# A decoder layer on eight cores: key copies cut in two, an output projection cut into eight parts, and a context product as three fp32r products

## The chip, the cores and the metric

The kernel runs on all 8 cores of one Trainium2 chip (two dies, cores 0 to 3 and 4 to 7). Each core works on one sequence of the batch with all the weights; nothing passes between cores. A run's time is that of the slowest core, in microseconds (us) on the device.

## The reference

One pre-norm decoder layer, per sequence with x of 256 x 256 and a context of 1601 x 256:

```python
x = x + attn(layernorm(x))              # 16 heads of 128, 4 key/value heads, window 64
x = x + xattn(layernorm(x), ctx)        # below
x = x + ffn(layernorm(x))               # 8 experts of 256, top 2, every expert computed

def xattn(x, context):                  # 16 heads of 16
    ctx_img, ctx_txt = context[:, :257], context[:, 257:]        # 257 and 1344 rows
    q     = rms_norm(x @ q_w.T + q_b) * norm_q_w
    k     = rms_norm(ctx_txt @ k_w.T + k_b) * norm_k_w;  v     = ctx_txt @ v_w.T + v_b
    k_img = rms_norm(ctx_img @ k_img_w.T + k_img_b) * norm_k_img_w; v_img = ctx_img @ v_img_w.T + v_img_b
    return (attention(q, k, v) + attention(q, k_img, v_img)) @ o_w.T + o_b
```

## The kernel before

Every engine walks the same list, `SCHEDULE`, made by `schedule()`, and takes the events that are its own. An event's place in the list is therefore its place in each engine's order; engines meet at semaphores. Products go to the eight PSUM banks, handed out by `bank_uses()` from the table `BANKS`, one row for each of three stretches of the list.

**The front.** The 1601 context rows are 13 tiles of 128 in seven chunks (`CHUNKS`). For a chunk, `ct` transposes the rows on PE (L657) and ACT copies the result to `ctxT` (L857); for each tile, `kv` multiplies it by the joined key and value weights `xkv_w`, 512 columns wide, in fp32 (L667), and DVE adds the biases (L1046, L1047). Between these stand, by the list `FRONT`, the products of the self-attention: `xt` (the transpose of the normed x, L583), `ak` for keys and values and `aq` for queries (`project`, L559), `vt` (L603). The chunk after next is transposed right behind the last product of a chunk. The third chunk, `ct 2`, needs the third load of context rows (`load_text(4, MIX)`, L472, one semaphore for six tiles).

**The keys.** The key path then runs beside the self-attention: sums of squares on ACT (L864), their inverse root on POOL (`kr`, L1208), scaling on DVE (`sc`, L1056), transpose on PE (`kt`, L678), and the split of each key into three bf16 parts in `kp` (ACT L875 and L882, DVE L1070, POOL `kp` L1246). When all seven chunks are split, SP issues `krow` (two rows that name the kind of a key, L523) and `kd`: for each of the four head groups g, seven copies (`PARTS`) of 64 rows from `kp` into 16 partitions of `KS` (L530). One copy carries all 1601 keys. `KS` lies over the weights and tiles of the front, so the copies wait until those are read.

**The stretch ahead of the cross-attention.** The self-attention's eight steps are `s` (scores, L612 and L620; DVE row maximum L1016), `e` (exponential, ACT L844), `n` (norm, DVE L1023), `t` (transpose, L627; ACT copy L853), `v` (L637) and `vc` (DVE copy to `OT`, L1031). `o t` projects a tile of 128 rows of x (L647) over 16 heads, in four parts of four heads. Behind `o 0` comes a chain for the first tile: `X` plus the projection (DVE L1037), layer norm (`x1`, `xa`), `xT` (L684), `q` (L691, DVE L1086), its inverse root on POOL, `qr` (DVE L1097 to L1104: the query in three bf16 parts, counted by `q_parts`), `qc` (ACT L900), `qx` (L698, ACT L905). Then `mx`: 16 products (4 heads x 4 ranges of keys, L708), of each of which DVE takes the row maximum (L1109); `mred` (L1114) and `mpost` (L715) put the maxima into the query. Between the `mx` stand the four parts of `o 1`.

**The cross-attention** is 8 phases (4 head groups x 2 tiles) of 7 steps: `st` (scores, L731), exponential (ACT L918), `pv` (L749), with the next phase's `mx` between. The maxima of phase g need the key copies of group g. Beside it POOL splits the experts' weights into two fp32r halves (`ws`: L1265, L1271), each expert after its load (`wd`, L543); the first load waits for all key copies. Last comes the feed-forward part, whose products are sums of three fp32r products, high x high, high x low and low x high (`product`, L554).

Of the kernel before, what the change touches and what calls it, by code (L numbers as in the profile page):

```python
# [28 lines left out]
F32 = mybir.dt.float32  # L29
# [3 lines left out]
ALU = mybir.AluOpType  # L33
# [45 lines left out]
NCH = len(CHUNKS)  # L79
NORM_BATCHES = [(0, 6), (6, 13)]  # L80
# [53 lines left out]
FRONT = [(("ak", 0), 0), (("ak", 1), 1), (("aq", 0), 1), (("aq", 1), 1), (("ak", 2), 1), (("ak", 3), 2), (("vt", 0), 1), (("vt", 1), 0),  # L134
# [3 lines left out]
class Context:  # L138
# [4 lines left out]
    def __init__(self):  # L143
# [3 lines left out]
        self.after += [(13, g) for g in ([("kr", 1), ("kp", 2)], [], [("sc", 3)], [("kt", 3), ("sc", 4)],  # L147
# [4 lines left out]
    def product(self):  # L152

        t = self.made
        self.made += 1
        j, i = chunk_of(t)
        last = t + 1 == CHUNKS[j][1]
        return [("kv", t)] + self.squares(t) + ([("ct", j + 2)] if last and j + 2 < NCH else [])

# [13 lines left out]
def schedule():  # L173

    context = Context()
    ev = [("ln",), ("ct", 0)] + context.product() + [("xt",), ("ct", 1)]
# [62 lines left out]
    for e in range(1, E - 1):  # L239
# [11 lines left out]
         MISC1 | {"v": (4,), "o": (5,), "s": (0, 1), "t": (2, 3), "mx": (0, 1, 2, 3)},  # L251
# [26 lines left out]
def decoder_layer(nc, a, out):  # L278
    ctx = ExitStack()
    with ctx:  # L280
# [46 lines left out]
        with ExitStack() as sa:  # L327
# [24 lines left out]
            PT = sb("PT", [P, 2, 512], stack=sa)  # L352
            OT = sb("OT", [P, HQ, S], stack=sa)
# [7 lines left out]
            kindf = OT[0:2, :, :].rearrange("p h n -> p (h n)")[:, 0:NKEY]  # L361
# [44 lines left out]
        exp_first = sem("exp_first")  # L406
        ctx_loaded = [sem(f"ctx_loaded{i}") for i in range(4)]
# [53 lines left out]
        def _(sp):  # L461
# [19 lines left out]

            load_text(0, 2, ctx_loaded[0])
# [31 lines left out]
            for e in SCHEDULE:  # L514
                kind_, arg = e[0], e[1:]
                if kind_ == "krow":
# [3 lines left out]
                    wait_all_read(sp, [("ak", k) for k in range(2)])  # L520
                    sp.wait_ge(k_split, NCH)
                    for half in range(2):
                        sp.dma_start(KS[half][KROWS:XROWS, :, :, :].rearrange("p g h n -> p (g h) n"),  # L523
                                     kind.unsqueeze(1).to_broadcast([2, NH // 2, NKEY])).then_inc(kind_rows, 16)
                elif kind_ == "kd":

                    g = arg[0]
                    half, r = divmod(g, 2)
                    for i, (pk, _) in enumerate(PARTS):
                        sp.dma_start(KS[half][XD * i:XD * (i + 1), r, :, :], kp[64 * r:64 * r + 64, pk, half, :]).then_inc(ks_loaded[g], 16)  # L530
# [3 lines left out]
                elif kind_ == "wd":  # L534
                    ex = arg[0]
                    if ex == 0:
                        wait_read(sp, "o", NT - 1)
                        for g in range(NG):
                            sp.wait_ge(ks_loaded[g], 16 * NPART)
# [10 lines left out]
        def _(pe):  # L550
# [13 lines left out]
            for e in SCHEDULE:  # L564
# [75 lines left out]
                elif kind_ == "o":  # L640
# [3 lines left out]
                    if part % 2 == 0:  # L644
                        wait_all_read(pe, [("v", 4 * t + 2 * k + part // 2) for k in range(2)])
# [670 lines left out]
```

## Time and profile before

| | us |
|---|---|
| median of the timed runs | 265.84 (lowest 265.64) |
| the profiled execution | 266.39 |
| its span, slowest core (core 4) | 264.6 |
| spans of the eight cores | 259.1 to 264.6 |
| PE busy on core 4 | 237.5 (90% of the span) |
| DVE, ACT, POOL busy on core 4 | 153.4, 129.1, 68.7 |

A span runs from a core's first to its last instruction; the execution is 1.8 us longer than the slowest span. Times in views are counted from the start of the span. A line of a timeline has the start, the length, the engine, the source line, the operation with the tiles it writes and reads, and how often it stands there in a row; in brackets, the idle time ahead of it and what ended that. Matmuls are pipelined, so what a group costs is read from one group's start to the next one's.

### The profile page before, as it was taken

The numbers are of one execution on the slowest core, as the hardware profiler recorded it, in microseconds if no ns is written. First come the engines' busy times: TensorE is split into PE (matmuls) and PEld (weight loads), VectorE is DVE, ScalarE is ACT, GpSimd is POOL, SyncE is SP. The second block draws the span as 40 slices with busy tenths as digits, with TensorE's granted clock in tenths as the row PEclk, the third lists the DMA queues.
The fourth block names the chain that finished last, engine by engine and source line by source line (L and its number), as shares of the span: only waits on it lengthen the run. The fifth ranks groups of instructions, "written<-read, shape, count | busy, mean of one in ns | idle before, by whom it ended". The sixth has DMA issues, their size and how long they took to land.

```text
span 264.6 us, 5729 instructions; the slowest of 8 cores (259.1 to 264.6 us)
## 1 busy us (share of the span) xinstructions
PE 237.5 (90%) x2312; PEld 173.4 (66%) x2312; DVE 153.4 (58%) x359; ACT 129.1 (49%) x255; POOL 68.7 (26%) x101
## 2 busy tenths in 40 slices
PE   1589999998889985888969999999999999999995
PEld 1167656467778863655646676666666655999995
DVE  0433238543878256389748877888888014276445
ACT  3022421375895344015644877757666851664230
POOL 6000230035042040003032991002749100019200
PEclk9999999999999999799986999999999999999999
DMA  6899891000000599999947254000033400000001
GB/s 147 216 345 254 223 264 52 1 1 0 2 0 1 105 122 121 123 121 124 128 67 229 83 159 123 2 2 0 6 119 117 126 4 0 0 2 0 2 0 40
DMA packets 18720, 22.71 MB, mean 86 GB/s; under 512 B 2339, under 2 KB 15332, under 8 KB 18694
## 3 DMA queue, kind: packets, MB, share of 16 engines
q1 hardware_dynamic: 18694, 22.35, 39.6%
q8 instruction: 18, 0.29, 0.5%
q14 instruction: 8, 0.07, 0.1%
HBM read 16.24 MB, written 0.26 MB: 62 GB/s over the span
## 4 chain that ended last, share of the span: by engine, by line
PE 74%; DVE 12%; issue 4%; ACT 3%; DMA 3%; POOL 1%; SPq 1%; DVEq 0%; ACTq 0%
PE psum L554 13%; PE psum L749 12%; PE psum L708 9%; PE psum L731 8%; PE psum L667 7%; PE psum L559 7%; PE psum L647 4%; DVE xmax L1109 4%; DMA X<-in_x 3%; PE psum L578 3%; PE psum L637 2%; DVE ks_wq L1070 2%; PE psum L627 1%; ACT PX L918 1%; DVE PA L1023 1%
## 5 line engine op out<-in xcount | busy, mean ns | idle before, releaser
L1109 DVE TENSOR_REDUCE xmax<-psum 128x1 f32<-128x448 f32 (+1 forms) x128 | 68.5, 570 | 22.4 <-PE psum L708 21.6
L918 ACT ACTIVATE PX<-psum 128x1024 f32<-128x1024 f32 (+1 forms) x56 | 53.7, 962 | 25.7 <-PE psum L731 25.1
L1271 POOL TENSOR_TENSOR w3p<-w,w3p 128x512 fp32r<-128x512 f32 (+1 forms) x30 | 31.8, 1096 | 29.6 <-ACT w3p L936 29.2
L749 PE MATMUL psum<-PX,Vc 128*17 128x128 f32 (+1 forms) x896 | 36.7, 281 | 3.1 <-issue 2.1
L667 PE MATMUL psum<-ks_made 128*128 128x512 f32 (+2 forms) x56 | 26.5, 632 | 4.1 <-DMA ks_made<-in_wT_v 3.6
L749 PEld LDWEIGHTS psum<-PX,Vc 128*17 128x17 f32 (+1 forms) x896 | 20.3, 98 | 14.5 <-issue 10.3
L554 PE MATMUL psum<-XT,w3p 128*128 128x256 f32 x192 | 24.2, 283 | 0.3 <-issue 0.3
L554 PEld LDWEIGHTS psum<-XT,w3p 128*128 128x128 f32 x192 | 23.4, 191 | 0.8 <-issue 0.8
L708 PE MATMUL psum<-ks_wq,QS 112*128 112x448 bf16 x64 | 20.8, 355 | 0.1
L708 PE MATMUL psum<-ks_made,QS 112*128 112x448 bf16 x64 | 18.4, 338 | 1.6 <-ACT QS L905 0.8
L559 PE MATMUL psum<-XT,ks_wq 128*128 128x256 f32 x80 | 18.7, 380 | 0.0
L559 PEld LDWEIGHTS psum<-XT,ks_wq 128*128 128x128 f32 x80 | 15.0, 190 | 5.4 <-issue 3.5
L667 PEld LDWEIGHTS psum<-ks_made 128*128 128x128 f32 (+2 forms) x56 | 9.5, 188 | 12.2 <-issue 10.9
L647 PE MATMUL psum<-wo,OT 128*128 128x256 f32 x64 | 16.1, 403 | 1.3 <-DVE OT L1031 1.3
L731 PE MATMUL psum<-QS,ks_made 114*128 114x128 bf16 (+1 forms) x208 | 17.1, 226 | 0.0
L731 PEld LDWEIGHTS psum<-QS,ks_made 114*128 114x128 bf16 (+1 forms) x208 | 14.8, 103 | 3.2 <-issue 0.9
L731 PE MATMUL psum<-QS,ks_wq 114*128 114x128 bf16 (+1 forms) x208 | 16.3, 219 | 0.0
L1246 POOL TENSOR_TENSOR kp<-ks_wq,kp 128x512 bf16<-128x512 f32 (+2 forms) x7 | 7.7, 1096 | 31.6 <-ACT kp L882 31.6
L731 PEld LDWEIGHTS psum<-QS,ks_wq 114*128 114x128 bf16 (+1 forms) x208 | 13.3, 99 | 3.1 <-issue 1.5
L1207 POOL TENSOR_SCALAR pool_newton_v<-meanvar 128x1 f32<-128x1 f32 x3 | 0.9, 297 | 54.8 <-DVE meanvar L1077 31.2
L647 PEld LDWEIGHTS psum<-wo,OT 128*128 128x128 f32 x64 | 12.6, 205 | 3.6 <-issue 1.8
L1046 DVE TENSOR_TENSOR ctxk<-psum,ks_made 128x256 f32<-128x256 f32 (+2 forms) x14 | 5.9, 421 | 14.3 <-PE psum L667 14.0
(156 smaller groups left out, 354.1 us busy)
## 6 DMA issues: line engine op xcount, KB each, us to landing
ks_made<-kp SPq DMA_DIRECT2D x14, 200.1 KB, 9.9
ks_wq<-kp SPq DMA_DIRECT2D x14, 200.1 KB, 21.8
ks_wq<-in_L_attn_Wq SPq DMA_DIRECT2D x4, 512.0 KB, 9.9
wo<-in_L_attn_Wo SPq DMA_DIRECT2D x1, 2048.0 KB, 15.5
w<-in_L_ffn_Wg SPq DMA_DIRECT2D x8, 256.0 KB, 2.8
w<-in_L_ffn_Wu SPq DMA_DIRECT2D x8, 256.0 KB, 3.1
w<-in_L_ffn_Wd SPq DMA_DIRECT2D x8, 256.0 KB, 4.1
ctxk<-in_ctx SPq DMA_DIRECT2D x1, 768.0 KB, 10.9
```

What stands on the lines that cost most here:

```text
L554: mm = pe.matmul(dst, stationary(s_), moving(m_), start=first and k == 0, stop=last and k == 2)
L559: mm = pe.matmul(dst, w[:, f, head * HD:(head + 1) * HD], XT[:, f, :], start=(f == 0), stop=(f == FT - 1))
L578: pe.matmul(bank[b], identb[:, :], identb[:, :].unsqueeze(1).to_broadcast([P, 4, P]), start=True, stop=True)
L647: mm = pe.matmul(dst[:, 0:D], OT[:, h, t * P:(t + 1) * P], wo[:, h, :], start=(h == 0), stop=(h == HQ - 1))
L667: mm = pe.matmul(dst[r0:r1, :], ctxT[:, j % 2, f, i0 * P + r0:i0 * P + r1], xkv_w[i][:, f, :], start=(f == 0), stop=(f == FT - 1))
L708: pe.matmul(dst[:, 0:kn], QS[0:KROWS, g, h, qt * P:(qt + 1) * P], KS[g // 2][0:KROWS, g % 2, h, k0:k0 + kn], start=True, stop=True).then_i ...
L731: mm = pe.matmul(psum[0:kn, b + k, h * P:(h + 1) * P], KS[g // 2][0:XROWS, g % 2, h, t * P:t * P + kn], QS[0:XROWS, g, h, qt * P:(qt + 1) ...
L749: mm = pe.matmul(OBv[32 * h:32 * h + VW, v // (MIX + 1), (g % 2) * P:(g % 2 + 1) * P], Vc[0:kn, v, GH * g + h, :], PX[0:kn, s % XP_RING, k ...
L918: act.activation(PX[0:kn, s % XP_RING, 0:nt, :], psum[0:kn, b:b + nt, :], ACT.Exp, scale=float(XD) ** -0.5).then_inc(done, 1)
L1109: dve.tensor_reduce(xmax[:, ph, h, w, i:i + 1], src[:, 0:MAX_CHUNKS[c][1]], X_AXIS, ALU.max).then_inc(done, 1)
L1246: pool.tensor_tensor(kp[:, 2, :, k0:k1], kw[:, j % KW_RING, :, 0:k1 - k0], kp[:, 1, :, k0:k1], ALU.subtract).then_inc(k_split, 1)
L1271: ins = pool.tensor_tensor(w3p[ex][:, 1, j, f, :], w3[:, ex % W_RAW, j, f, :], w3p[ex][:, 0, j, f, :].bitcast(F32), ALU.subtract)
```

## The change

- **Order of the front.** Tile 1's product moves up behind tile 0's, ahead of `xt`. Then come `ak 0`, `ct 1` and `ct 2`; the rest of `FRONT` is as it was.
- **Text tiles 2 to 9** (chunks 1 to 4, `SPLIT`): ACT writes the transposed rows as fp32r (high half), DVE subtracts it from the bank to get the low half, and only then the bank is free. `xs` makes the high half of the text weights on ACT, POOL the low half. `kv` of these eight tiles is `product` for each of the two row blocks: six fp32r products of 512 columns.
- **Early copies** (`ka`, behind `kr 1` and `kp 2`): once the front's tiles are read and three chunks are split, SP issues one kind row and, for groups 0 to 2, the copies of keys 0 to 767. The late copies carry keys 768 to 1600 for these groups and all keys for group 3. Waits on a group's copies count both.
- **The stretch.** `o` is cut into eight parts of two heads; the self-attention's last steps all stand within `o 0` or right behind it, and the parts of `o 1` stand between groups of three or four `mx`. `xT`, `q` and `qx` have one bank (6), `v` two (4 and 7).
- **POOL's first weight split** waits until the second tile's query parts are made (`q_parts`).
- `kindf` moves from `OT` to `QS`; the new halves lie where `OT` lies.

```diff
+SPLIT = range(1, 5)
+KEARLY = 3
-FRONT = [(("ak", 0), 0), (("ak", 1), 1), (("aq", 0), 1), (("aq", 1), 1), ...
+FRONT = [(("ak", 1), 0), (("aq", 0), 1), (("aq", 1), 1), ...
-        self.after += [(13, g) for g in ([("kr", 1), ("kp", 2)], [], [("sc", 3)], [("kt", 3), ("sc", 4)],
+        self.after += [(13, g) for g in ([("kr", 1), ("kp", 2), ("ka",)], [], [("sc", 3)], [("kt", 3), ("sc", 4)],
...
-    ev = [("ln",), ("ct", 0)] + context.product() + [("xt",), ("ct", 1)]
+    two = context.product() + context.product(ahead=False)
+    ev = [("ln",), ("ct", 0)] + [e for e in two if e[0] == "kv"] + [("xs",), ("xt",)] + [e for e in two if e[0] == "sq"]
+    ev += [("ak", 0), ("ct", 1), ("ct", 2)]
...
-    ev += [("n", 4), ("v", 3), ("vc", 3), ("s", 6), ("e", 5), ("o", 0, 0), ("n", 5), ("e", 6), ("o", 0, 1), ("t", 4), ("n", 6),
-           ("o", 0, 2), ("o", 0, 3), ("x1", 0), ("xa", 0), ("v", 4), ("t", 5), ("xT", 0), ("vc", 4), ("s", 7), ("q", 0), ("qsq", 0),
-           ("v", 5), ("t", 6), ("vc", 5), ("e", 7), ("v", 6), ("vc", 6), ("qr", 0)] + [("qc", 0, i) for i in range(len(QSLOT))]
-    ev += [("o", 1, 0), ("qx", 0, 0), ("n", 7)] + some(4) + [("t", 7), ("o", 1, 1)] + some(4) + [("v", 7), ("vc", 7), ("qx", 0, 1)] + some(4)
-    ev += [("o", 1, 2)] + some(len(early))
-    ev += [("mred", 0), ("o", 1, 3), ("mpost", 0)] + maxima(1)[:EARLY] + [("x1", 1), ("xa", 1), ("wd", 0), ("wd", 1), ("wrd",)]
+    ev += [("n", 4), ("v", 3), ("vc", 3), ("s", 6), ("e", 5), ("o", 0, 0), ("o", 0, 1), ("n", 5), ("e", 6), ("s", 7), ("o", 0, 2), ("o", 0, 3),
+           ("t", 4), ("n", 6), ("e", 7), ("o", 0, 4), ("o", 0, 5), ("n", 7), ("o", 0, 6), ("o", 0, 7), ("x1", 0), ("xa", 0), ("t", 5), ("v", 4),
+           ("vc", 4), ("xT", 0), ("t", 6), ("q", 0), ("qsq", 0), ("v", 5), ("vc", 5), ("t", 7), ("v", 6), ("vc", 6), ("v", 7), ("qr", 0)]
+    ev += [("qc", 0, i) for i in range(len(QSLOT))] + [("vc", 7), ("o", 1, 0), ("o", 1, 1), ("qx", 0, 0), ("o", 1, 2)] + some(4) + [("o", 1, 3)]
+    ev += some(3) + [("o", 1, 4)] + some(3) + [("qx", 0, 1), ("o", 1, 5)] + some(3) + [("o", 1, 6)] + some(len(early))
+    ev += [("mred", 0), ("o", 1, 7), ("mpost", 0)] + maxima(1)[:EARLY] + [("x1", 1), ("xa", 1), ("wd", 0), ("wd", 1), ("wrd",)]
...
-         MISC1 | {"v": (4,), "o": (5,), "s": (0, 1), "t": (2, 3), "mx": (0, 1, 2, 3)},
+         dict.fromkeys(("xT", "q", "qx"), (6,)) | {"v": (4, 7), "o": (5,), "s": (0, 1), "t": (2, 3), "mx": (0, 1, 2, 3)},
...
+                if kind_ == "ka":
+                    sp.wait_ge(const_ready, 1)
                     sp.wait_ge(kind_cast, 1)
                     wait_all_read(sp, [("kv", t) for t in range(KT_TILES)])
                     wait_all_read(sp, [("ak", k) for k in range(2)])
+                    wait_all_read(sp, [("aq", k) for k in range(HQ // 2)])
+                    sp.wait_ge(k_split, KEARLY)
+                    kind_row(0)
+                    for g in range(NG - 1):
+                        key_copies(g, 0, chunk_keys(KEARLY)[0])
...
+                    if t == CHUNKS[SPLIT[0]][0]:
+                        pe.wait_ge(xkv_lo, 1)
+                    for f in range(FT if j in SPLIT else 0):
+                        mm = product(dst, lambda p: ctx_hl[:, j % 2, p, f, i0 * P:(i0 + 1) * P], lambda p: xkv_hl[:, p, f, :], f == 0, f == FT - 1)
...
+                    if arg[0] in SPLIT:
+                        act.activation(ctx_hl[:, arg[0] % 2, 0, :, :], src_f, ACT.Copy).then_inc(ctx_hi, 1)
...
+                elif kind_ == "ct" and arg[0] in SPLIT:
+                    j = arg[0]
+                    dve.wait_ge(ctx_hi, j - SPLIT[0] + 1)
+                    dve.tensor_tensor(ctx_hl[:, j % 2, 1, :, :], src.rearrange("p (f n) -> p f n", f=FT), ctx_hl[:, j % 2, 0, :, :].bitcast(F32),
+                                      ALU.subtract).then_inc(done, 1)
...
+            pool.wait_ge(xkv_hi, 1)
+            pool.tensor_tensor(xkv_hl[:, 1, :, :], xkv_w[0], xkv_hl[:, 0, :, :].bitcast(F32), ALU.subtract).then_inc(xkv_lo, 1)
...
                     ex = arg[0]
+                    if ex == 0:
+                        pool.wait_ge(q_parts, 3 * NT)
```

## Rows read from the trace of the kernel before

**Rows 1.** Cores: span and mean granted TensorE clock.
```profile
core 1: 264.4 us, clock 0.981
...
core 4: 264.6 us, clock 0.981
```

**Rows 2.** Windows, core 4: stretch, length, busy us (instructions) by engine, PEclk, DMA share, GB/s.
```profile
14.00:64.00 50.00, 49.31 (x195) 33.07 (x196) 19.84 (x48) 18.68 (x50) 8.78 (x17) 1.00 0.51 145
64.00:84.00 20.00, 16.25 (x118) 14.20 (x117) 16.21 (x42) 15.51 (x64) 5.61 (x8) 1.00 0.00 1
...
104.00:112.00 8.00, 6.14 (x24) 4.60 (x25) 3.13 (x7) 0.69 (x2) 0.00 (x0) 0.79 1.04 121
...
132.00:145.00 13.00, 10.91 (x136) 6.69 (x136) 8.08 (x18) 6.48 (x10) 3.09 (x8) 0.74 0.67 154
```

**Rows 3.** Timeline, core 4, PE in the front from the first context product.
```profile
8.41 3.75 PE L667 MATMUL psum<-ks_made 128*128 128x512 f32 x4 [3.61 <-DMA ks_made<-in_wT_v]
13.97 1.11 PE L583 MATMUL psum<-ident,ks_made 128*128 128x128 f32 x4 [1.82 <-DVE ks_made L988]
...
20.30 0.60 PE L657 MATMUL psum<-ident,ctxk 128*128 128x128 f32 x4
...
22.46 1.88 PE L667 MATMUL psum<-ks_made 128*128 128x512 f32 x4
24.18 1.89 PE L559 MATMUL psum<-XT,ks_wq 128*128 128x256 f32 x8
```

**Rows 4.** Timeline of PE, core 1: the third transpose in the same front.
```profile
21.72 0.85 PE L657 MATMUL psum<-ident,ctxk 128*128 128x128 f32 x4 [3.50 <-DMA ctxk<-in_ctx]
22.37 3.40 PE L559 MATMUL psum<-XT,ks_made 128*128 128x256 f32 x8
```

**Rows 5.** Timeline, core 4, the stretch ahead of the cross-attention.
```profile
84.13 1.05 PE L620 MATMUL psum<-KT,QT 128*128 128x128 f32 x8
...
85.02 3.62 PE L647 MATMUL psum<-wo,OT 128*128 128x256 f32 x16
...
92.57 0.42 DVE L1037 TENSOR_TENSOR X<-X,psum 128x256 f32<-128x256 f32 x1 [3.93 <-PE psum L647]
...
100.42 0.48 DVE L1097 SCALAR_TENSOR_TENSOR qraw<-qraw,q_rstd,norm_q 128x256 f32<-128x256 f32 x1
...
104.63 2.02 DVE L1109 TENSOR_REDUCE xmax<-psum 128x1 f32<-128x448 f32 x4 [1.35 <-PE psum L708]
...
107.61 3.05 PE L647 MATMUL psum<-wo,OT 128*128 128x256 f32 x8
...
118.00 0.18 DVE L1114 TENSOR_REDUCE qparts<-xmax 128x8 bf16<-128x24 f32 x1
...
119.60 0.61 PE L731 MATMUL psum<-QS,ks_made 114*128 114x128 bf16 x8
```

**Rows 6.** Timeline of PE, core 1: the stretch's first and last group.
```profile
88.13 1.24 PE L647 MATMUL psum<-wo,OT 128*128 128x256 f32 x5
...
123.78 0.61 PE L731 MATMUL psum<-QS,ks_made 114*128 114x128 bf16 x8
```

**Rows 7.** Timeline of PE, core 4: a gap within one group of products.
```profile
137.84 1.04 PE L749 MATMUL psum<-PX,Vc 128*17 128x128 f32 x12 [2.09 <-issue]
```

**Rows 8.** Timeline, core 4: SP's third context load, and how long such loads took to land.
```profile
6.70 0.63 SPq L472 DMA_DIRECT2D ctxk<-in_ctx  x1
...
DMA to landing us min/median/max: 2.7/7.2/10.9
```

**Rows 9.** The chain of work that ended last, core 4: start, length, its fp32r part.
```profile
225.49 33.16 PE psum L554 x276
```

**Rows 10.** Timeline, core 4: the third key split, the first copies, the first expert load.
```profile
64.58 1.13 POOL L1246 TENSOR_TENSOR kp<-ks_wq,kp 128x512 bf16<-128x512 f32 x1
...
85.87 14.58 SPq L530 DMA_DIRECT2D ks_made<-kp  x14
...
136.94 0.40 SPq L543 DMA_DIRECT2D w<-in_L_ffn_Wg  x1
```

**Rows 11.** Costliest groups: busy, mean ns of one | idle time before, what ended it.
```profile
L1271 POOL TENSOR_TENSOR w3p<-w,w3p 128x512 fp32r<-128x512 f32 (+1 forms) x30 | 31.8, 1096 | 29.6 <-ACT w3p L936 29.2
```

More of the change, by code:

```diff
@@ L150, in __init__, with product @@
                                          [("kp", 6), ("krow",)] + [("kd", g) for g in range(NG)])]
-    def product(self):
+    def product(self, ahead=True):
         t = self.made
@@ L157, in product @@
         last = t + 1 == CHUNKS[j][1]
-        return [("kv", t)] + self.squares(t) + ([("ct", j + 2)] if last and j + 2 < NCH else [])
+        return [("kv", t)] + self.squares(t) + ([("ct", j + 2)] if ahead and last and j + 2 < NCH else [])
     def squares(self, until):
@@ L352, in decoder_layer @@
             PT = sb("PT", [P, 2, 512], stack=sa)
+            with ExitStack() as sk:
+                xkv_hl = sb("xkv_hl", [P, 2, FT, 2 * D], F32R, stack=sk)
+                ctx_hl = sb("ctx_hl", [P, 2, 2, FT, S], F32R, stack=sk)
             OT = sb("OT", [P, HQ, S], stack=sa)
@@ L480, in load_kv_bias, with kind_row, key_copies @@
                 sp.dma_start(xkv_b[i][:, D:2 * D], a[f"L0_xattn_v{s}_b"].partition_broadcast(P)).then_inc(load_kvb[i], 16)
+            def kind_row(half):
+                sp.dma_start(KS[half][KROWS:XROWS, :, :, :].rearrange("p g h n -> p (g h) n"),
+                             kind.unsqueeze(1).to_broadcast([2, NH // 2, NKEY])).then_inc(kind_rows, 16)
+            def key_copies(g, k0, k1):
+                half, r = divmod(g, 2)
+                for i, (pk, _) in enumerate(PARTS):
+                    sp.dma_start(KS[half][XD * i:XD * (i + 1), r, :, k0:k1], kp[64 * r:64 * r + 64, pk, half, k0:k1]).then_inc(ks_loaded[g], 16)
             load_text(0, 2, ctx_loaded[0])
@@ L520, in _ @@
                     wait_all_read(sp, [("ak", k) for k in range(2)])
+                    wait_all_read(sp, [("aq", k) for k in range(HQ // 2)])
[3 more added lines that the diff above has]
+                        key_copies(g, 0, chunk_keys(KEARLY)[0])
+                elif kind_ == "krow":
                     sp.wait_ge(k_split, NCH)
-                    for half in range(2):
-                        sp.dma_start(KS[half][KROWS:XROWS, :, :, :].rearrange("p g h n -> p (g h) n"),
-                                     kind.unsqueeze(1).to_broadcast([2, NH // 2, NKEY])).then_inc(kind_rows, 16)
+                    kind_row(1)
                 elif kind_ == "kd":
[L527 to L530, printed above, removed]
+                    key_copies(arg[0], chunk_keys(KEARLY)[0] if arg[0] < NG - 1 else 0, NKEY)
                 elif kind_ == "wrd":
@@ L643, in _ @@
                         pe.wait_ge(load_o, 16)
-                    if part % 2 == 0:
-                        wait_all_read(pe, [("v", 4 * t + 2 * k + part // 2) for k in range(2)])
-                    for h in range(4 * part, 4 * part + 4):
+                    if part % 4 == 0:
+                        wait_all_read(pe, [("v", 4 * t + 2 * k + part // 4) for k in range(2)])
+                    for h in range(2 * part, 2 * part + 2):
                         mm = pe.matmul(dst[:, 0:D], OT[:, h, t * P:(t + 1) * P], wo[:, h, :], start=(h == 0), stop=(h == HQ - 1))
-                    if part == 3:
+                    if part == 7:
                         mm.then_inc(done, 1)
@@ L664, in _ @@
                         pe.wait_ge(load_xkv[i], 32)
-                    for i, r0, r1 in kinds_of(t):
+                    if t == CHUNKS[SPLIT[0]][0]:
+                        pe.wait_ge(xkv_lo, 1)
+                    for f in range(FT if j in SPLIT else 0):
+                        mm = product(dst, lambda p: ctx_hl[:, j % 2, p, f, i0 * P:(i0 + 1) * P], lambda p: xkv_hl[:, p, f, :], f == 0, f == FT - 1)
+                    for i, r0, r1 in kinds_of(t) if j not in SPLIT else ():
                         for f in range(FT):
@@ L856, in _ @@
                     wait_full(act, *e)
-                    act.activation(ctxT[:, arg[0] % 2, :, 0:k1 - k0], src_f[:, :, 0:k1 - k0], ACT.Copy).then_inc(done, 1)
+                    if arg[0] in SPLIT:
+                        act.activation(ctx_hl[:, arg[0] % 2, 0, :, :], src_f, ACT.Copy).then_inc(ctx_hi, 1)
+                    else:
+                        act.activation(ctxT[:, arg[0] % 2, :, 0:k1 - k0], src_f[:, :, 0:k1 - k0], ACT.Copy).then_inc(done, 1)
+                elif kind_ == "xs":
+                    act.wait_ge(load_xkv[0], 32)
+                    act.activation(xkv_hl[:, 0, :, :], xkv_w[0], ACT.Copy).then_inc(xkv_hi, 1)
                 elif kind_ == "sq":
@@ L1031, in _ @@
                     dve.tensor_copy(OT[:, 8 * j:8 * j + 8, blk * WIN:(blk + 1) * WIN], src.rearrange("p (h n) -> p h n", h=8)).then_inc(done, 1)
-                elif kind_ == "o" and arg[1] == 3:
+                elif kind_ == "o" and arg[1] == 7:
                     t = arg[0]
```

10 lines of the change are left out of this document (5 added, 5 removed).

## The prediction

> **What bounds the kernel now.** I read the cores first: the slowest two end within 0.2 us of each other, core 4 at 264.6 and core 1 at 264.4 [rows 1], and they lose time in different places, so each part below is worked out for both. The windows by stage come next [rows 2]. In the front (14 to 64) PE is busy 49.31 of 50 us: only less PE work, or work moved ahead of it, shortens it. In 64 to 84 the key path and the softmax on DVE and ACT set the pace, and the DMA engines stand idle. In 104 to 112 PE is granted 0.79 of its clock, and in 132 to 145 0.74: it falls to 1.2 GHz for part of each, behind a stretch in which PE idled.
>
> The timelines say why. On core 4 the first context product starts at 8.41, the transpose of x at 13.97 waits for DVE with 1.82 us idle before it, and the third context transpose runs at 20.30 with no wait [rows 3]. On core 1 that transpose waits 3.50 us for its load and starts at 21.72; the product behind it then takes 3.40 us, half speed, against 1.89 on core 4 [rows 3, 4]. In the stretch ahead of the cross-attention the first score step starts at 119.60, 34.6 us after the first output projection at 85.02 [rows 5]; on core 1 it takes 35.7 us, 88.13 to 123.78 [rows 6]. In it DVE takes four maxima in 2.02 us, but the sixteen take from 104.63 to 118.00, since PE feeds them four at a time with projections between, and those run at half clock (eight in 3.05 us; sixteen took 3.62) [rows 5]. From the first score step to the end core 4 needs 145.0 us (264.6 - 119.6) and core 1 140.6 (264.4 - 123.8) [rows 1, 5, 6]: the 4.4 between them is core 4's gap of 2.09 us inside a group of products that waited for nothing the profile shows [rows 7] and the half clock behind it. That gap ends at 137.84, just after the last key copy: the expert loads that wait for all copies start at 136.94 [rows 10].
>
> **The change part by part.**
>
> *The context product.* Today a text tile costs 1.72 us (22.46 to the next group at 24.18) for four fp32 records of 512 columns [rows 3], 0.43 each. An fp32r product of 256 columns takes 0.120 us (33.16 us for 276 [rows 9]), stalls included. Six products of 512 columns then cost at most 6 x 0.24 = 1.44 us a tile. The other bound is the fp32 record as two passes of 512 columns, 0.215 each: 1.29. I take 1.29, because 0.120 holds the weight load beside a short stream and a stream of 512 covers it better: 0.43 saved on each of eight tiles, 3.4 us; at 1.44 it is 2.2.
>
> New work for it: four subtractions on DVE (a maximum over 448 columns takes 0.51 [rows 5], so about 0.6 each, an estimate), in a front where DVE is busy 19.84 of 50 us [rows 2]; a chunk is transposed one chunk ahead, and that cover hides ACT and DVE in a row. Without it a tile would wait some 1.2 us. Queued behind DVE's wait for ACT's high half are the bias additions of the next tile, which come a product later. ACT's pass over the weights has the 5 us between the weights' landing at 8.41 and the transpose at 13.97 [rows 3]; POOL's pass is 1024 columns, two of its 1.1 us [rows 11], done long before tile 2. Both: nothing. Their cover is the third context load, below.
>
> *The order of the front.* Tile 1's product moves into PE's time before 13.97; the second and third transposes follow `ak 0`. On core 4 the load of the third was issued at 6.70 and took the longest of these, 10.9 [rows 8]: landed at 17.6. PE gets there between 17.4 and 18.9: from 13.97 a transpose 0.4, its copy by ACT 0.85 (estimate), `ak 0` 1.7 (eight records of half the width), a transpose 0.4, and up to 1.5 more if tile 1's product ahead of them still runs at half speed. So the transpose moves from 20.30 to 18.3 in the middle, 2.0 us saved. On core 1 the load lands at 21.7 [rows 4], PE waits for it as now, and nothing is saved: everything hoisted ahead of it is hidden in the wait. I take zero for the late core, between 0 and 2.7 for all.
>
> *The stretch.* Same products, new order; DVE's chain counts. `s 7` (1.1 us, 84.13 to 85.02 and the mask product ahead of it [rows 5]) now stands inside `o 0`, and it writes the bank that `e 6` must first empty, about 0.8 us of wait (estimate): the addition to X moves from 92.57 to about 94.8. From there to the first query part was 7.85 us (to 100.42); with `s 7` and the copies of `v` moved out of its way I take 6.8: 101.6. Query parts to the first maximum, 4.2 as now (100.42 to 104.63): 105.8. Then the sixteen maxima run back to back, 4 x 2.02 = 8.1, because the parts of `o 1` (0.87 at full clock) fit between groups of three: 113.9 against 118.00. With 1.6 to the first score step (118.00 to 119.60) that is 115.5: 4.1 saved on core 4, whose stretch becomes 30.5 us. On core 1 it is 35.7 - 30.5 = 5.2. The estimates leave it between 2 and 6.
>
> *The early copies.* Row by row: 28 copies of 64 rows x 3202 bytes are 205 KB each, 5.74 MB; at the 121 GB/s that the DMA engines move when full [rows 2] that is 47 us, and from 85.87 to 136.94 they took 51 [rows 10]. The change issues 21 copies of 98 KB from the third split on, whose end at 65.7 [rows 10] is 20 us ahead of the late ones, in a stretch with idle DMA engines: 2.06 MB, 17 us. Late ones: 3.67 MB, 30 us. So the keys are all there at about 116 instead of 137, before the products of the cross-attention become dense. By that core 4's gap goes, and its tail becomes core 1's 140.6: 4.4 saved on core 4, nothing on core 1. SP's new waits cost nothing, since it has no other work there; queued behind them are the late copies and the expert loads, which come 20 us later.
>
> The 121 GB/s I read as a limit by bytes. The Trainium skill (SBUF — State Buffer, Door 1: The DMA port swizzle) has the bandwidth set by how many ports the partitions reach, with 104 GB/s for 16 partitions at 1 MiB, which agrees with copies into 16 partitions. The same skill speaks against the cut (DMA: Bandwidth & Descriptors, Rules for kernel authors): many small transfers should be made one, each paying a fixed part; by its 2 us, 21 more copies would add 42 us to the keys, if nothing overlapped, and the sum would go the way of the last rival below. The rows leave room for 0.13 us a copy: 51.1 / 28 = 1.82 us each, of which 1.69 are bytes.
>
> *The hold on POOL* costs nothing: its weight splits have 29.2 us of idle time ahead of the last ones [rows 11]. What is queued behind it, the next splits and loads, shares that cover.
>
> **The sum.** Core 1: 264.4 - 3.4 - 0 - 5.2 - 0 = 255.8. Core 4: 264.6 - 3.4 - 2.0 - 4.1 - 4.4 = 250.7. The late core sets the time. The profiled execution was 1.8 longer than its span (266.39), so 257.6; the median of the runs shown, 265.84, is 0.5 below that execution, which I leave out.
>
> **The rivals.**
>
> *No core is late.* If the third load lands by 18 on all cores, the slowest is like core 4: 250.7 + 1.8 = 252.5. For it: only the wait of rows 4 makes core 1 what it is. Against: loads of eight cores share the memory in every run.
>
> *The half clock falls again in the stretch.* PE has only the products between DVE's maxima there; at 1.2 GHz five parts of `o 1` and the sixteen products of the maxima, 7.3 us at full speed, become 14.6 and set the pace in DVE's place. That gives all of the 5.2 back: 262.8. For it: the clock fell at this place on core 4 [rows 2]. Against: PE's gaps are shorter in the new order.
>
> *The gap of 2.09 moves to the late core*, since DMA traffic now also fills 65 to 84: with its half clock 4.4, 262.0. Against: PE issues few instructions there.
>
> *The copies cost by the piece* (the slower side). If a half copy took the 1.82 us of a whole one, 49 would take 89 us. On core 1 they would start at 65.4 (65.7 + 3.1 - 3.4), and group 1, the 35th, lands at 129; three of its maxima stand ahead of the first score step, due at 115.2. So 13.9 us late: 271.5. It is slower than before from 1.67 us a copy up, and harmless below 1.42. Against: 0.13 us of fixed cost.
>
> **Chances.** Late core, as summed: 0.57, by itself 254 to 260.5 (split product 2.2 to 3.4, stretch 2 to 6). No late core 0.18; half clock 0.14; gap moved 0.05; copies by the piece 0.04; 0.02 for what I don't see. The likeliest gives 257.6. The range 251 to 263.5 holds the first four. Two per cent, about what a measurement of this kernel tells from no change, is 5.3 us: below 260.5 is faster. That is the first two cases, 0.75; the next two are the same; the last is split, so 0.22 the same and 0.03 slower.
>
> **What would show it.** Right: eight tiles of six records at about 0.215; the third transpose waiting for its load on some core; the maxima without gaps between; the first score step about 30.5 us behind the first projection; the first expert load some 20 us earlier; 140.6 from the first score step to the end on all cores. Wrong: fp32r records near 0.43, which would cost 6.9 instead of saving 3.4; group 0's copies ending DVE's or PE's wait; a granted clock below 1 in the stretch; a new gap in the tail.

## The result, and the profile after

The changed kernel took 257.3 us in the median, against 257.6 predicted: 0.967 of the kernel before, 95% interval 0.961 to 0.9725. That lies in the range, on the faster side. Its profiled execution took 255.72 us, 2.5 more than the span of its slowest core.

The cores come first, as in [rows 1]: span and mean granted TensorE clock.

```profile
core 3: 252.9 us, clock 1.000
core 4: 252.5 us, clock 1.000
core 5: 253.2 us, clock 1.000
...
core 7: 251.8 us, clock 0.998
```

The eight cores, which lay between 259 and 265 before, now end within 1.5 us of each other at full clock. In two further executions the slowest core ended at 254.7 and 254.5.

The front on core 5, as in [rows 3]: PE's timeline (start, length, operation, idle time before it and what ended it).

```profile
7.45 5.65 PE L690 MATMUL psum<-ks_made 128*128 128x512 f32 x8 [2.33 <-DMA ks_made<-in_wT_v]
13.69 0.66 PE L602 MATMUL psum<-ident,ks_made 128*128 128x128 f32 x4 [0.58 <-DVE ks_made L1017]
...
19.73 0.63 PE L676 MATMUL psum<-ident,ctxk 128*128 128x128 f32 x4 [2.27 <-DMA ctxk<-in_ctx]
...
21.74 1.74 PE L573 MATMUL psum<-xkv_hl,ctx_hl 128*128 128x512 f32 x6
23.32 1.89 PE L578 MATMUL psum<-XT,ks_wq 128*128 128x256 f32 x8
24.86 1.73 PE L573 MATMUL psum<-xkv_hl,ctx_hl 128*128 128x512 f32 x6
```

The same view of core 7:

```profile
17.78 1.05 PE L676 MATMUL psum<-ident,ctxk 128*128 128x128 f32 x8
...
80.63 1.89 PE L666 MATMUL psum<-wo,OT 128*128 128x256 f32 x8
```

On core 7 the second and third context transposes run as one group of eight without a wait; on core 5 the third waits 2.27 us for its load, as core 1 did in [rows 4], though now the half clock does not follow. Cores 3, 4 and 5 wait there (1.32, 0.38 and 2.27 us), the other five do not, and these three are the ones that end last. A split tile and the projection behind it take 3.12 us (21.74 to 24.86), against 3.45 on core 4 before (22.46, in [rows 3], to the next tile at 25.91). More than half of that gain stands in the projection's own distance to the next group: 1.54 us (23.32 to 24.86) against 1.73.

The stretch on core 5, timeline of PE, DVE and SP in order of time, answers to [rows 5]:

```profile
63.78 9.75 SPq L497 DMA_DIRECT2D ks_made<-kp  x14
...
82.10 10.15 SPq L497 DMA_DIRECT2D ks_made<-kp  x14
...
82.15 1.89 PE L666 MATMUL psum<-wo,OT 128*128 128x256 f32 x8
...
91.84 0.42 DVE L1066 TENSOR_TENSOR X<-X,psum 128x256 f32<-128x256 f32 x1 [0.52 <-PE psum L666]
...
98.73 0.48 DVE L1131 SCALAR_TENSOR_TENSOR qraw<-qraw,q_rstd,norm_q 128x256 f32<-128x256 f32 x1 [0.28 <-POOL q_rstd L1246]
...
102.96 7.79 DVE L1143 TENSOR_REDUCE xmax<-psum 128x1 f32<-128x448 f32 x16 [1.56 <-PE psum L731]
...
112.48 0.61 PE L754 MATMUL psum<-QS,ks_made 114*128 114x128 bf16 x8
...
112.57 0.40 SPq L562 DMA_DIRECT2D w<-in_L_ffn_Wg  x1
```

The sixteen maxima are one group of 7.79 us. The first score step stands 30.3 us behind the first projection (82.15 to 112.48), on all eight cores. All keys are there when it starts: the first expert load, which waits for them, follows at 112.57, against 136.94 in [rows 10]. From the first score step to the end every core takes 140.6 to 141.0 us.

### The profile page after: what moved, and what is told of

Its sections match the earlier page's. It is cut to its first block, busy times and chain, and to the rows that moved or that the text cites. A ratio compares the mean times of both kernels' runs of the same rounds, so it can differ in the third digit from the quotient of the medians.

```text
span 252.9 us, 5790 instructions; the slowest of 8 cores (251.7 to 253.2 us)
## 1 busy us (share of the span) xinstructions
PE 229.2 (91%) x2328; PEld 172.1 (68%) x2328; DVE 157.1 (62%) x363; ACT 130.2 (51%) x256; POOL 70.9 (28%) x102
## 4 chain that ended last, share of the span: by engine, by line
PE 68%; DVE 15%; DMA 5%; ACT 4%; issue 4%; SPq 2%; POOL 2%; DVEq 0%; ACTq 0%
PE psum L573 18%; PE psum L772 11%; PE psum L731 8%; PE psum L754 8%; PE psum L578 6%; DVE xmax L1143 5%; DMA ctxk<-in_ctx 5%; PE psum L597 3%; PE psum L666 2%; PE psum L690 2%; DVE ks_wq L1104 2%; DVE PA L1052 1%; ACT PX L947 1%; PE psum L646 1%; PE psum L656 1%
## 5 line engine op out<-in xcount | busy, mean ns | idle before, releaser
L1143 DVE TENSOR_REDUCE xmax<-psum 128x1 f32<-128x448 f32 (+1 forms) x128 | 67.7, 569 | 14.0 <-PE psum L731 13.4
L772 PE MATMUL psum<-PX,Vc 128*17 128x128 f32 (+1 forms) x896 | 35.2, 275 | 1.0 <-ACT Osb L953 0.7
L772 PEld LDWEIGHTS psum<-PX,Vc 128*17 128x17 f32 (+1 forms) x896 | 19.7, 96 | 11.6 <-issue 7.5
L731 PE MATMUL psum<-ks_wq,QS 112*128 112x448 bf16 x64 | 19.9, 339 | 1.1 <-DVE xmax L1143 0.9
L754 PE MATMUL psum<-QS,ks_made 114*128 114x128 bf16 (+1 forms) x208 | 16.2, 219 | 0.0
L754 PEld LDWEIGHTS psum<-QS,ks_made 114*128 114x128 bf16 (+1 forms) x208 | 14.0, 99 | 2.7
L690 PE MATMUL psum<-ks_made 128*128 128x512 f32 (+2 forms) x24 | 11.8, 709 | 2.7 <-DMA ks_made<-in_wT_v 2.6
L1211 DVE TENSOR_TENSOR hf<-silu,psum 128x512 f32<-128x512 f32 x8 | 5.5, 689 | 13.9 <-ACT silu L975 13.9
L573 PE MATMUL psum<-xkv_hl,ctx_hl 128*128 128x512 f32 x48 | 13.6, 419 | 0.4 <-DVE Vc L1081 0.4
L573 PE MATMUL psum<-w3p,hT 128*128 128x256 f32 x96 | 12.7, 283 | 0.2 <-DVE hT L1215 0.2
```

What stands on the lines that cost most here:

```text
L573: mm = pe.matmul(dst, stationary(s_), moving(m_), start=first and k == 0, stop=last and k == 2)
L690: mm = pe.matmul(dst[r0:r1, :], ctxT[:, j % 2, f, i0 * P + r0:i0 * P + r1], xkv_w[i][:, f, :], start=(f == 0), stop=(f == FT - 1))
L731: pe.matmul(dst[:, 0:kn], QS[0:KROWS, g, h, qt * P:(qt + 1) * P], KS[g // 2][0:KROWS, g % 2, h, k0:k0 + kn], start=True, stop=True).then_i ...
L754: mm = pe.matmul(psum[0:kn, b + k, h * P:(h + 1) * P], KS[g // 2][0:XROWS, g % 2, h, t * P:t * P + kn], QS[0:XROWS, g, h, qt * P:(qt + 1) ...
L772: mm = pe.matmul(OBv[32 * h:32 * h + VW, v // (MIX + 1), (g % 2) * P:(g % 2 + 1) * P], Vc[0:kn, v, GH * g + h, :], PX[0:kn, s % XP_RING, k ...
L1143: dve.tensor_reduce(xmax[:, ph, h, w, i:i + 1], src[:, 0:MAX_CHUNKS[c][1]], X_AXIS, ALU.max).then_inc(done, 1)
```

## Experiments

They ran on several chips; a ratio is always against the kernel before on the same chip. A difference between cores or stretches is read inside one execution, since the late load moves the total by a few microseconds from one execution to the next.

### fp32_tiles: the split product taken back

```diff
-SPLIT = range(1, 5)
+SPLIT = ()
-                    if t == CHUNKS[SPLIT[0]][0]:
+                    if SPLIT and t == CHUNKS[SPLIT[0]][0]:
```

> The changed kernel with the eight text tiles' context product put back to four fp32 records a tile; all else stays, the two passes over the weights too (their result is not read). Theory one (the fp32r tile is worth what the spacings of the trace say): from the third context transpose to the first record of the image tile takes 28.6 us as before the change instead of 26.3, every core ends 2.3 us later, about 259.6 us in all. As the prediction sized it (0.43 a tile, eight tiles): 3.4 us, 260.7. Rival: the late third context load sets the front, so the core that waits for it loses 2.3 all the same, since the eight tiles stand behind that wait; a gain of nothing (257.3) would say that another engine than TensorE paced those tiles.

Median 258.06 us, 0.9675 (0.9515 to 0.9836). PE's timeline of core 7, which waits for no load in either kernel:

```profile
17.74 1.09 PE L676 MATMUL psum<-ident,ctxk 128*128 128x128 f32 x8
...
20.39 1.88 PE L690 MATMUL psum<-ks_made 128*128 128x512 f32 x4
22.11 1.89 PE L578 MATMUL psum<-XT,ks_wq 128*128 128x256 f32 x8
...
82.95 1.89 PE L666 MATMUL psum<-wo,OT 128*128 128x256 f32 x8
```

From that pair of transposes to the first projection it takes 65.21 us (17.74 to 82.95); with the split product 62.85 (17.78 to 80.63). The product saves 2.4 us, 0.3 a tile, not 3.4. The totals can't show this: they differ by 0.8, since how late the load is differs too.

### third_load_first: the load that only some cores wait for

```diff
+            load_text(4, 6, ctx_loaded[2])
             load_heads(wq, "L0_attn_Wq", 0, 4, load_q[0])
-            load_text(4, MIX, ctx_loaded[2])
+            load_text(6, MIX, ctx_loaded[4])
...
-                    pe.wait_ge(ctx_loaded[(0, 1, 2, 2, 2, 3, 3)[j]], 64 if j >= 5 else 16)
+                    pe.wait_ge(ctx_loaded[(0, 1, 2, 4, 4, 3, 3)[j]], 64 if j >= 5 else 16)
```

> The changed kernel with the third context load cut in two: tiles 4 and 5, which the third context transpose reads, are issued ahead of the first quarter of the query weights, tiles 6 to 9 behind it. Theory one (a core whose third load is late sets the time): the transpose waits on no core and starts at 17.3 to 18.2 on all, the slowest core ends at about 252 instead of 253.2 to 254.7, and the median comes to 254.5 to 255, about 0.958 of the kernel before. Rival one: the query weights are then late instead, the first query projection (21.8 to 23.3 us) or the fourth context transpose (24.9 to 26.4) waits by the same 1 to 3 us, 257.3. Rival two: what differs between cores lies elsewhere, 257.3 and the spread of the cores' ends stays.

Median 255.0 us, 0.955 (0.9455 to 0.9645). Its cores, the fastest and the slowest:

```profile
core 3: 251.5 us, clock 1.000
core 4: 252.4 us, clock 1.000
```

In the profiled execution no core waits at the third transpose, none waits for the query weights in its place, and the spread of the ends falls from 1.5 to 0.9 us. The slowest core ends at 252.4 to 253.2 in its four executions, where the changed kernel's ends at 253.2, 254.5 and 254.7. Together with the three waiting cores that ended last in the changed kernel, this shows that the late core sets the time there; for the executions without a trace it is inferred.

### old_stretch: the order of the stretch taken back

```diff
+    ev += [("n", 4), ("v", 3), ("vc", 3), ("s", 6), ("e", 5)] + two(0, 0) + [("n", 5), ("e", 6)] + two(0, 1) + [("t", 4), ("n", 6)]
+    ev += two(0, 2) + two(0, 3) + [("x1", 0), ("xa", 0), ("v", 4), ("t", 5), ("xT", 0), ("vc", 4), ("s", 7), ("q", 0), ("qsq", 0),
...
-         dict.fromkeys(("xT", "q", "qx"), (6,)) | {"v": (4, 7), "o": (5,), "s": (0, 1), "t": (2, 3), "mx": (0, 1, 2, 3)},
+         MISC1 | {"v": (4,), "o": (5,), "s": (0, 1), "t": (2, 3), "mx": (0, 1, 2, 3)},
```

Here `two(t, k)` stands for the two eighths of the old quarter `k`; the rest of the order is that of the kernel before.

> The changed kernel with the order of the stretch ahead of the cross-attention, and its banks, as before the change; split products, front and early copies stay. Theory one (the prediction's): from the first output projection to the first score step takes 34.6 us again instead of 30.4, with half clock in it; about 261.4 us in all. Rival one: the old stretch was long only because the key copies ran beside it and TensorE's clock fell for that; then with part of the copies gone it takes about 32.5 (full clock takes 2 us off), 259.4. Rival two: the order gave nothing, 257.3.

Median 263.36 us, 0.9849 (0.9706 to 0.9991). The stretch takes 33.0 us on cores 3 and 5 and 34.7 to 35.7 on the other six. The windows of core 3 (stretch, length, busy time by engine, PEclk, DMA share, GB/s), then of core 0:

```profile
core 3: us, PE busy (x) PEld busy (x) DVE busy (x) ACT busy (x) POOL busy (x), PEclk, DMA share, GB/s
...
101.00:116.00 15.00, 12.33 (x73) 8.27 (x71) 11.13 (x24) 2.67 (x4) 0.00 (x0) 1.00 0.73 104
...
core 0: us, PE busy (x) PEld busy (x) DVE busy (x) ACT busy (x) POOL busy (x), PEclk, DMA share, GB/s
...
101.00:116.00 15.00, 12.85 (x55) 8.93 (x55) 8.92 (x20) 1.78 (x3) 0.00 (x0) 0.77 0.69 79
```

Up to there the two cores run the same work at the same distances: from the first projection to the first product for a maximum it is 19.22 us on core 3 and 19.23 on core 0. Then core 0 is granted 0.77 on average, 1.2 GHz for 6.8 us from 101.3 on, and core 3 all of 2.4 GHz. So the new order is worth 2.7 us by itself (33.0 to 30.3) and 1.7 to 2.7 more where the clock would have fallen. Rival one had the size for the two cores at full clock; the clock still fell on six with a third of the copies gone. (The totals differ by 6.1 us, more than the stretch: the slowest core here, core 4, also waits 2.80 us for its third load, with half clock behind it.)

### late_keys: the key copies whole and late again

```diff
                     sp.wait_ge(k_split, KEARLY)
-                    kind_row(0)
-                    for g in range(NG - 1):
-                        key_copies(g, 0, chunk_keys(KEARLY)[0])
...
+                    kind_row(0)
                     kind_row(1)
...
-                    key_copies(arg[0], chunk_keys(KEARLY)[0] if arg[0] < NG - 1 else 0, NKEY)
+                    key_copies(arg[0], 0, NKEY)
```

> The changed kernel with all 28 key copies whole and late, behind the last split, as before the change; nothing else differs. They then run from about 82 to 133 us on a core whose first score step starts at 112. Theory one (as in the prediction, the copies matter only through the gap of TensorE that falls when they are in flight): about half of the cores show an idle time of some 2 us in the products of the first steps and half clock behind it, 2 to 4.4 us, so 259 to 261 in all; the other cores end as in the changed kernel. Theory two (the earlier stretch needs earlier keys): the fourth group of keys lands at about 133 and its first maximum is due at 133 to 135, the third lands at 120 and is due at 121 to 123: a wait of 0 to 2 us for the copies on all cores, 257 to 259. Rival: no gap and no wait, 257.3.

Median 264.59 us, 0.988 (0.9697 to 1.0063): some 7 us slower than the changed kernel (6 by the ratios), more than any theory had. The tail takes 146.3 to 148.5 us on all eight cores instead of 140.6 to 141.0. PE and SP on core 1:

```profile
125.77 0.41 PE L770 MATMUL psum<-PX,Vc 65*17 65x128 f32 x6
131.24 0.61 PE L770 MATMUL psum<-PX,Vc 65*17 65x128 f32 x2 [5.07 <-issue]
...
131.57 0.40 SPq L560 DMA_DIRECT2D w<-in_L_ffn_Wg  x1
...
132.13 1.06 PE L752 MATMUL psum<-QS,ks_made 114*128 114x128 bf16 x8
```

This is the gap of [rows 7], inside a group of products that waits for no data. It now stands on all eight cores, 3.3 to 5.2 us long, and ends 0.3 to 2.6 us ahead of the first expert load, that is, as the last copies land. From 128.7 on, within the gap, the clock is halved for 6.8 us: a score step takes 1.06 against 0.61. The DMA engines of core 1 within the gap (queue, kind: packets, MB, share of time):

```profile
q1 hardware_dynamic: 150, 0.36, 57.2%
q8 instruction: 1, 0.02, 2.1%
q14 instruction: 1, 0.01, 1.2%
```

So instruction packets move in the gap, among the key copies. The gap starts 15.4 us behind the first score step here and 16.2 on core 4 before, and it belongs to a place in the program: on all eight cores here, and on the four that had it before (0, 2, 4 and 6), TensorE stops after 1463 to 1467 of the products and weight loads in its trace. The changed kernel's order gets there 10 us earlier (126.2 against 135.8), the late copies end only 5 us earlier, and so the gap grows.

The packets of queue 8 point to what TensorE stops for. There are 18 of them in the span, of 16 KB each, one for some 270 of TensorE's records, so I take them for its instructions. On all twelve cores with the gap one of them lands late, and the gap ends 1.2 to 1.7 us after it: here the packet runs from 127.91 to 129.64 and TensorE goes on at 131.24; on core 4 before it ran from 134.81 to 136.49, and TensorE went on at 137.84. On the four cores without the gap before, that packet ended 1.35 to 1.73 us ahead of the same place; on core 5 of the changed kernel 6.1 us ahead (120.93 against 127.04).

### late_keys_two: the late copies, two at a time

```diff
                 for i, (pk, _) in enumerate(PARTS):
+                    if i >= 2:
+                        sp.wait_ge(ks_loaded[g][i % 2], 16 * (i // 2))
...
```

> The kernel with all key copies late (label late_keys), but never more than two copies of a group handed to the DMA queues at a time: each waits until the one two before it has landed. Theory one (TensorE's instructions wait behind every copy that is already handed over): with at most about 0.4 MB ahead of them instead of up to 1 MB, the idle time of 3.3 to 5.2 us falls to 2 or less, whether or not the copies still run at that point. Theory two (they are slowed as long as any copy runs, however many wait): the idle time stays at 4 to 5 us or lasts until the copies end. Either way the copies take longer, 55 to 60 us instead of 51, so the fourth group may be waited for, by 2 to 5 us, as an idle time that a copy ends: 260 to 264 by theory one, 263 to 267 by theory two.

Median 268.7 us, 1.0085 (1.0048 to 1.0122). PE's waits of core 0 from 105 to 150 (us in all, times, longest):

```profile
PE psum L733 <- DMA ks_made<-kp: 5.3, 1, 5.3
PE psum L733 <- DMA ks_wq<-kp: 2.6, 1, 2.6
PE psum L733 <- DVE xmax L1145: 0.9, 1, 0.9
PE psum L733 <- issue: 0.9, 1, 0.9
```

The gap inside the products is gone on all cores, though the copies run on until 143 and later. What is left are waits at the first maximum of a group, for its keys (on cores 1 and 3 the profile names no releaser for the second of them, 2.3 to 2.4 us): a copy lands 4.3 us after its issue (14.7 when all are handed over at once), but the 28 take some 63 us. The first of these waits lies ahead of the first score step, so the stretch takes 35.8 us, and the total is above what either theory had.

For the gap, theory one holds: it needs many copies handed over ahead. The instruction packet of that place now starts when TensorE is at about its 1200th to 1240th record and ends more than 9 us ahead of the place; in late_keys it started 8 to 9 us after TensorE had passed the 1240th. So the waits for keys are not what hides the gap here: the first is over before the packet is asked for, the second comes after it has landed. That the packets of queue 8 are TensorE's instructions is a reading of their spacing; no row names their engine.

### no_hold: GpSimd's wait taken away

```diff
                     ex = arg[0]
-                    if ex == 0:
-                        pool.wait_ge(q_parts, 3 * NT)
```

> The changed kernel without GpSimd's wait for the query parts ahead of the first expert split. Theory (the prediction's): the wait costs and gives nothing, because that split has some 30 us of idle time on GpSimd ahead of it; the same cores' ends but for the late load, 252 to 254.7, and 257.3 in all. Rival: the split then takes a place ahead of the second query's inverse root and the query parts come late; up to 2 splits of 1.1 us, 258 to 259.5.

Median 263.19 us, 0.9888 (0.9832 to 0.9943): 5.9 slower than the changed kernel, where the theory had nothing and the rival 2.2 at most. The second set of query parts on core 1, timeline of DVE and POOL, and the product of PE that waits for them:

```profile
128.37 1.16 DVE L1143 TENSOR_REDUCE xmax<-psum 128x1 f32<-128x448 f32 x2 [0.43 <-PE psum L731]
...
128.70 3.95 POOL L1307 TENSOR_TENSOR w3p<-w,w3p 128x512 fp32r<-128x512 f32 x3
129.44 0.81 DVE L1131 SCALAR_TENSOR_TENSOR qraw<-qraw,q_rstd,norm_q 128x256 f32<-128x256 f32 x1
130.29 1.24 DVE L1133 CAST qparts<-qraw 128x256 bf16<-128x256 f32 x1
131.56 1.37 DVE L1135 TENSOR_TENSOR xn<-qraw,qparts 128x256 f32<-128x256 f32 x1
132.97 1.44 DVE L1136 CAST qparts<-xn 128x256 bf16<-128x256 f32 x1
...
134.34 3.89 POOL L1307 TENSOR_TENSOR w3p<-w,w3p 128x512 fp32r<-128x512 f32 x3
134.44 1.44 DVE L1138 TENSOR_TENSOR qparts<-xn,qparts 128x256 bf16<-128x256 f32 x1
...
136.47 0.56 PE L731 MATMUL psum<-ks_wq,QS 112*128 112x448 bf16 x1 [5.33 <-DVE xmax L1143]
```

And in the changed kernel, core 5:

```profile
130.66 0.29 DVE L1133 CAST qparts<-qraw 128x256 bf16<-128x256 f32 x1
130.99 0.43 DVE L1135 TENSOR_TENSOR xn<-qraw,qparts 128x256 f32<-128x256 f32 x1
...
132.27 1.46 POOL L1303 CAST w3p<-w 128x1536 fp32r<-128x1536 f32 x1 [4.35 <-DVE qparts L1138]
```

Beside GpSimd's split each of DVE's SBUF instructions takes about as long as one of GpSimd's: the five take 6.3 us (0.81 + 1.24 + 1.37 + 1.44 + 1.44) instead of 1.9. The maxima, which read PSUM, keep their pace. The next maxima come late, TensorE idles 5.3 us, its clock is half for 6.8, and the tail is 146.5 to 147.6. The rival had the order wrong: GpSimd's splits start behind the second query's inverse root (at 127.15), and it is VectorE that they slow. The Trainium skill (SBUF — State Buffer, SBUF: two separate sides) has VectorE and GpSimd share a port pair as an exclusive lock, held for a whole instruction; the rows agree: 1.24 to 1.44 against 3.95 / 3 = 1.3 a GpSimd instruction.

### before_early_copies and before_early_hold: the copies alone on the kernel before

The first adds to the kernel before the 21 early copies, as the change has them; the second adds the hold as well.

> The kernel before with one part of the change alone: 21 key copies cut and started behind the third split; fp32 tiles, front and stretch as before. Theory one (the gap of TensorE in the first steps is a wait behind the copies, so it goes once they land ahead of it): all eight cores need 140.6 from the first score step to the end, those that needed 143.4 to 145.0 too; the cores without the gap gain nothing there. The time is then set by the core whose third context load is late, 264.4 if it is as late as in the profile, 262.5 if none is: 263.5 to 266 in all, 0.99 to 1.00 of the kernel before. Theory two (the copies also slow the stretch beside them): the stretch, 34.6 to 35.7, gets shorter by 1 to 2.7 with them gone from its second half; 261 to 263. Rival: the gap comes from the place in the program, not from the copies, and stays: 265.7.

Median 272.15 us, 1.0194 (1.0125 to 1.0262): slower. TensorE's gap is gone, and yet the tail is 146.4 to 147.3 on all cores. The expert weights are loaded 20 us earlier (the first load is issued at 116.58 on core 4), GpSimd starts on them, and DVE's second query parts take 6.3 us there too. The stretch stays at 34.6 to 35.4, so theory two falls.

> The kernel before with the early key copies (label before_early_copies) and the hold on GpSimd's first expert split together. Theory one (earlier keys end TensorE's gap, but they also bring the expert weights and GpSimd's splits forward onto VectorE's second set of query parts, which the hold undoes): from the first score step to the end takes 140.6 us on all cores, instead of 146.4 to 147.2 without the hold, and 140.6 to 145.0 in the kernel before; the time is that of the late core, 263.5 to 267 in all, about 5 us below the run without the hold and within 1% of the kernel before. Theory two (the copies beside the rest cost time by themselves): the tail stays above 143 and the time above 268. Rival: the gap is only moved by the hold and half of the cores still show it, 265 to 269.

Median 267.89 us on a chip where the kernel before took 269.9, 0.9899 (0.9844 to 0.9954). Neither the gap nor the slow query parts are left (0.29 and 0.43 us on core 4). The tail is 140.8 us on cores 6 and 7 and 141.6 to 142.2 on the others, whose granted clock fell once more late in the span on this chip (to 0.81, for 11 to 15 us). But for that, theory one holds: alone the copies cost 2%, and with the hold they gain about 1%, since the slowest core (core 0 in the profile) is then one that waits 2.3 us for its load.

### third_load_s7: a faster version

```diff
-    ... ("o", 0, 1), ("n", 5), ("e", 6), ("s", 7), ("o", 0, 2), ("o", 0, 3),
+    ... ("o", 0, 1), ("n", 5), ("e", 6), ("o", 0, 2), ("o", 0, 3), ("s", 7),
```

on top of third_load_first.

> The kernel with the cut third context load (label third_load_first), and in the stretch the last score product of the self-attention moved behind two more parts of the output projection, which need no other engine. In the changed kernel that product waits 0.86 us for ScalarE to empty its bank, with those parts queued behind it. Theory one: the wait goes, the addition to X comes 0.9 us earlier and so does the first score step, 29.4 to 29.8 behind the first output projection instead of 30.3; 254.3 in all. Rival: the softmax of that last product sets the query's stretch as much as X does, and its later start gives the gain back: 30.3 to 31, 255 to 255.7.

Median 254.36 us, 0.9548 (0.9517 to 0.958). The stretch on core 7, timeline of PE and DVE:

```profile
81.86 3.62 PE L667 MATMUL psum<-wo,OT 128*128 128x256 f32 x16
85.32 0.38 PE L632 MATMUL psum<-mask,identb 128*128 128x512 bf16 x1
...
90.52 0.42 DVE L1067 TENSOR_TENSOR X<-X,psum 128x256 f32<-128x256 f32 x1 [0.52 <-PE psum L667]
...
111.16 0.61 PE L755 MATMUL psum<-QS,ks_made 114*128 114x128 bf16 x8
```

`s 7` no longer waits for ScalarE, X is ready 8.7 us behind the first projection instead of 9.7, and the first score step 29.3 instead of 30.3, on all cores. Theory one holds, a little better than it had (29.4 to 29.8). The slowest core ends at 251.8, against 252.4 in third_load_first; the two medians come from different chips, so the 1.0 us of the stretch says more than their difference.

## Why the prediction was right, and where its steps were not

The forecast of the late core was 255.8 for the span; the profiled execution had 253.2. At the first projection I had 88.13 - 3.4 = 84.7, and core 5 is there at 82.15. The difference is three terms: the split product 1.0 less than taken, the late load 2.0 earlier than on core 1 before (19.73 against 21.72), and 1.7 for the half clock that followed the wait there (66.4 from that transpose to the first projection against 64.7 on core 4) and did not here: 84.7 + 1.0 - 2.0 - 1.7 = 82.0. In the two other executions the slowest core ended at 254.7 and 254.5, probably for a later load (they have no trace), and an execution was 2.5 to 2.8 us longer than its slowest core, not 1.8. So the span was forecast too long and the rest too short, and that the median came within 0.3 us is luck. The range for the late core was also added up wrongly: with 2.2 for the product and 2 for the stretch its terms give 262.0 at the slow end, not 260.5.

- **The context product** was mis-sized: 0.43 saved a tile by 0.215 us a record; the run with the fp32 tiles says 0.30. By that a split tile costs 1.72 - 0.30 = 1.42 us, 0.24 a record, which is the bound that I had worked out and set aside, twice the 0.120 of 256 columns. That a long stream covers the weight load better was wrong. 2.2 to 3.4 was the range; 2.4 was measured. The cover for DVE, ScalarE and GpSimd held: TensorE's one wait for DVE at a context product, 0.4 us, stands in the run with fp32 tiles too.
- **The order of the front** gave nothing to the core that waits, as taken. For a core that does not wait I took 2.0, and between core 4 before and core 7 now it is 2.1: the third transpose is the second half of core 7's group at 17.78, so at about 18.2, in place of 20.30. But that is the clock more than the order. Core 4 was granted half clock until 17.8; core 5 before, at full clock from 11.7 on, has the same transpose as early as core 7 now:

```profile
18.36 0.63 PE L657 MATMUL psum<-ident,ctxk 128*128 128x128 f32 x4
```

In the changed kernel every core with a record of it is at full clock from 11.4 to 14.0 on. No run takes this order back alone, so what it is worth by itself stays open. third_load_first shows the late core to set the time, and that a kernel in which none is late, one of the rivals, is the faster one.

- **The stretch** was right term by term: X at +9.7 (9.8 predicted), the query parts at +16.6 (16.6), the first maximum at +20.8 (20.8), the maxima 7.8 (8.1), the first score step at +30.3 (30.5). The old order without its half clock takes 33.0, so two fifths to a half of the gain was the clock; the prediction did not part the two.
- **The early copies** were right in time and by bytes: the late ones take 30.5 us (82.10 to 112.57; 30 predicted), and the keys come with the first score step. (The 104 GB/s that the prediction set beside them is somewhat below these rows, 121 GB/s in one window and 112 over all copies, 5.74 MB in 51 us.) The failed step is their price. "Nothing on the late core" held against the kernel before alone. In the changed kernel, where TensorE gets to the same place 10 us sooner, the gap would stand on every core: late_keys puts the early copies at 6 to 7 us. The rival that moved the gap to the late core named it, and priced it at 4.4.
- **The hold on POOL** costs nothing, as taken, and still it was read wrongly. I looked at whom the wait delays, and GpSimd does have idle time there. What the wait protects I did not look at: with the expert loads 20 us earlier, as I forecast myself, the splits fall on DVE's second query parts, 6 us. A zero for the early copies and a zero for the hold were right only together; the sum came out because the change has both.
- **The rivals**: no half clock came in the stretch and the copies do not cost by the piece, so neither price arose.

## What to carry to other kernels

Price each part of a change against the schedule that the other parts leave, not against the old one: the early copies were worth about 1% on the kernel before, 6 to 7 us after the stretch became shorter, and less than nothing without the hold. Of a wait that looks free, ask what it keeps apart, on both engines. And where only some cores wait, look at that wait first: one load cut in two was worth about as much as the whole split product (2.3 us of the median, 2.4 of the front).

## What the runs showed of the hardware

- Bulk copies handed over in one go hold up TensorE inside a dense run of short products, up to 5.2 us, without any data being late; two at a time do not, but take longer (28 copies in 63 us against 50). On all twelve cores that show it, TensorE goes on 1.2 to 1.7 us after a late packet of instructions. The Trainium skill (Runtime: NRT & Kernel Launch, Instruction fetch mechanics) has the cost of fetching the next block of instructions as mostly hidden; here it was not, if these packets are TensorE's, and the measurement decides.
- Whether the clock falls is not fixed by the program: in old_stretch it fell to 1.2 GHz for 6.8 us on core 0 and not on core 3, with the same work at the same distances.
- A cast of 128 x 256 from SBUF on VectorE took 0.29 us alone and 1.24 to 1.44 beside GpSimd's SBUF instructions.
